# A second PSUM buffer for the projection of a state-space layer, and softplus, step size and dt*x one step further ahead

## What was changed

The projection x_ps and the transposed dt*x (d_ps) get two PSUM places each, in banks 4 and 6; transposes of other kinds then use bank 7 alone, but for two in the later stage. On TensorE the projection for step k+2 is issued ahead of the sums of step k-1, half of it ahead of the dt*x transpose. ScalarE does softplus for k+2 amid the decays of step k. VectorE computes the step size for k+2 behind scan 13 of step k (before: for k+1 behind scan 1); GpSimd's dt*x moves likewise. The B loads and the first part of the C loads are issued at the end of step 15, and C's second part behind the projection weights.

```diff
-    x_ps = ps[4][:, 0:TC]
+    x_ps = [ps[4][:, 0:TC], ps[6][:, 0:TC]]
+    d_ps = [ps[4][:, TC:2 * TC], ps[6][:, TC:2 * TC]]
     y_ps = ps[5][:, 0:TC]
-    d_ps = ps[5][:, TC:2 * TC]
-    m_ps = [ps[6], ps[7]]
+    def m_ps(key):
+        return ps[6] if key in (("q", NTB - 2, 0), ("q", NTB - 1, 0)) else ps[7]
...
 # sp_ssm
-            if dh == 0 and c >= 1:
-                sp_c_loads(e, c)
             if k + 3 < NK:
                 sp_wxt(e, k + 3)
+            if dh == 0 and c >= 1:
+                sp_c_load(e, c, 1)
...
             if dh == 14 and c + 1 < NCH:
                 sp_bc_store(e, c + 1)
+            if dh == 15 and c + 1 < NCH:
                 sp_b_loads(e, c + 1)
+                sp_c_load(e, c + 1, 0)
...
+    def act_early(e, k):
+        c, dh = divmod(k, ND)
+        if dh in (4, 5) and c >= 1:
+            act_evict(e, ("q", 2 * c - 6 + dh, 0))
+        if 8 <= dh <= 11 and c + 1 < NCH:
+            act_evict(e, ("x", c + 1, 2 * (dh - 8)))
...
 # act_ssm
-            for n in range(8, NST):
+            if k + 1 < NK:
+                act_dx_evict(e, k + 1)
+            for n in range(8, NST, 2):
                 act_decay(e, k, n)
+                act_decay(e, k, n + 1)
+                if n < 14 and k + 2 < NK:
+                    act_softplus(e, k + 2, (n - 8) // 2)
+                if n - 8 < NPE and k + 1 < NK:
+                    act_decay(e, k + 1, n - 8)
+                    act_decay(e, k + 1, n - 7)
+                if n == 10:
+                    act_early(e, k)
...
-            if k + 1 < NK:
-                act_dx_evict(e, k + 1)
-                for n in range(NPE):
-                    act_decay(e, k + 1, n)
             if k >= 1:
                 act_y(e, k - 1)
             act_rest(e, k)
...
             if not heavy:
                 act_slice(e, first, 0)
-            for step in range(3):
-                if k + 2 < NK:
-                    act_softplus(e, k + 2, step)
-                if k + 1 < NK and step < 2:
-                    act_decay(e, k + 1, NPE + 2 * step)
-                    act_decay(e, k + 1, NPE + 2 * step + 1)
+            if k + 1 < NK:
+                for n in range(NPE, 8):
+                    act_decay(e, k + 1, n)
...
 # dve, ssm
-                    if n == 1 and k + 1 < NK:
-                        step_size(k + 1)
+                    if n == 13 and k + 2 < NK:
+                        step_size(k + 2)
...
 # pool
+        pool_dx(e, 1)
         for k in range(NK):
-            if k + 1 < NK:
-                pool_dx(e, k + 1)
             pool_hc(e, k)
             if k + 1 < NK:
                 for g in range(NGU):
                     if g == 2:
+                        if k + 2 < NK:
+                            pool_dx(e, k + 2)
                         e.wait_ge(s_hc, k + 1)
                     pool_u(e, k + 1, g)
...
 # pe_ssm
         for k in range(NK):
             c, dh = divmod(k, ND)
-            if k >= 1:
-                pe_ysum(e, k - 1)
+            if k + 2 < NK:
+                pe_xproj(e, k + 2, 0)
             if k + 1 < NK:
                 pe_dx(e, k + 1)
+            if k + 2 < NK:
+                pe_xproj(e, k + 2, 1)
...
+            if k >= 1:
+                pe_ysum(e, k - 1)
...
-            if k + 2 < NK:
-                pe_xproj(e, k + 2)
             if k + 1 < NK:
                 pe_u(e, k + 1)
```

More of the change, by code:

```diff
@@ L310, in build_nc @@
     first_of[NK] = at
+    a_order = [(0, n) for n in range(8)]
+    for k in range(NK):
+        for n in range(8, NST, 2):
+            a_order += [(k, n), (k, n + 1)]
+            if n - 8 < NPE and k + 1 < NK:
+                a_order += [(k + 1, n - 8), (k + 1, n - 7)]
+        if k + 1 < NK:
+            a_order += [(k + 1, n) for n in range(NPE, 8)]
+    a_at = {kn: i + 1 for i, kn in enumerate(a_order)}
     def w_src(m, i):
@@ L372, in sp_b_loads, with sp_c_load @@
                         ).then_inc(s_bl[g], 16)
[L374 to L384, removed]
+    def sp_c_load(e, c, part):
+        if part == 0:
+            if c >= 1:
+                e.wait_ge(s_hcp, c * ND)
+            lo, hi = 0, NPC * TC
+        else:
+            if c >= 1:
+                e.wait_ge(s_hc, c * ND)
+            lo, hi = NPC * TC, NST * TC
+        e.dma_start(out=cbf[:, lo:hi],
+                    in_=bc_h[c, 4096 + lo:4096 + hi].partition_broadcast(128)
+                    ).then_inc(s_cl[part], 16)
     def sp_r1_store(e, tb):
@@ L402, in sp_ssm @@
         sp_b_loads(e, 0)
-        sp_c_loads(e, 0)
+        sp_c_load(e, 0, 0)
+        sp_c_load(e, 0, 1)
         sp_wxt(e, 2)
@@ L585, in act_evict @@
         i = misc[key]
-        src = m_ps[i % 2]
+        src = m_ps(key)
         e.wait_ge(s_mt, i + 1)
@@ L627, in act_y @@
         e.wait_ge(s_ys, k + 1)
-        e.wait_ge(s_dT, min(k + 3, NK))
         if dh == 0 and c >= 1:
@@ L649, in act_softplus @@
                 e.wait_ge(s_dt, k - 1)
-            e.activation(out=sp_, in_=x_ps, func=AF.Abs).then_inc(s_ab, 1)
+            e.activation(out=sp_, in_=x_ps[k % 2], func=AF.Abs).then_inc(s_ab, 1)
         elif step == 1:
@@ L677, in act_dx_evict @@
             e.wait_ge(s_uq, NPE // 2 * (k - 1))
-        e.activation(out=dxq[k % 2], in_=d_ps, func=AF.Copy).then_inc(s_de, 1)
+        e.activation(out=dxq[k % 2], in_=d_ps[k % 2], func=AF.Copy).then_inc(s_de, 1)
     def act_dxx(e, k):
@@ L693, in act_rest @@
         if dh == 4 and c >= 1:
-            act_evict(e, ("q", 2 * c - 2, 0))
             act_evict(e, ("q", 2 * c - 2, 1))
@@ L697, in act_rest @@
         if dh == 5 and c >= 1:
-            act_evict(e, ("q", 2 * c - 1, 0))
             act_evict(e, ("q", 2 * c - 1, 1))
@@ L704, in act_rest @@
         if 8 <= dh <= 11 and c + 1 < NCH:
-            act_evict(e, ("x", c + 1, 2 * (dh - 8)))
             act_evict(e, ("x", c + 1, 2 * (dh - 8) + 1))
@@ L739, in act_ssm @@
         act_evict(e, ("bt", 0))
-        for step in range(3):
-            act_softplus(e, 0, step)
+        for k in range(2):
+            for step in range(3):
+                act_softplus(e, k, step)
         e.wait_ge(s_an, 1)
@@ L747, in act_ssm @@
         act_dxx(e, 0)
-        for step in range(3):
-            act_softplus(e, 1, step)
         for k in range(NK):
@@ L752, in act_ssm @@
             first, end = first_of[k], first_of[k + 1]
-            for n in range(8, NST):
+            if k + 1 < NK:
+                act_dx_evict(e, k + 1)
+            for n in range(8, NST, 2):
                 act_decay(e, k, n)
+                act_decay(e, k, n + 1)
+                if n < 14 and k + 2 < NK:
+                    act_softplus(e, k + 2, (n - 8) // 2)
+                if n - 8 < NPE and k + 1 < NK:
+                    act_decay(e, k + 1, n - 8)
+                    act_decay(e, k + 1, n - 7)
+                if n == 10:
+                    act_early(e, k)
+                if n == 10 and (dh in (1, 2) and c >= 1 or dh == 7 and c + 1 < NCH):
+                    rstd_of(e, kr, 0, 2, epsc if dh != 2 else eps2c)
+                    kr += 1
                 if n == 12 and dh == 2 and c >= 1:
                     act_y_first(e, c)
-                if n == 11 and (dh in (1, 2) and c >= 1 or dh == 7 and c + 1 < NCH):
-                    rstd_of(e, kr, 0, 2, epsc if dh != 2 else eps2c)
-                    kr += 1
-            if k + 1 < NK:
-                act_dx_evict(e, k + 1)
-                for n in range(NPE):
-                    act_decay(e, k + 1, n)
             if k >= 1:
@@ L954, in step_size @@
             if k >= 2:
-                e.wait_ge(s_a, 16 * (k - 1))
+                e.wait_ge(s_a, a_at[(k - 2, NST - 1)])
                 e.wait_ge(s_dtx, k - 1)
-            e.scalar_tensor_tensor(out=dtb[k % 2], in0=x_ps, scalar=0.0,
+            e.scalar_tensor_tensor(out=dtb[k % 2], in0=x_ps[k % 2], scalar=0.0,
                                    in1=spt[k % 2], op0=ALU.max, op1=ALU.add).then_inc(s_dt, 1)
@@ L973, in ssm @@
             step_size(0)
+            step_size(1)
             for k in range(NK):
@@ L998, in ssm @@
                             e.wait_ge(s_u, NGU * k + (n - NPE) // 2 + 1)
-                        e.wait_ge(s_a, g + 2)
+                        e.wait_ge(s_a, a_at[(k, n + 1)])
                     if n < NPE:
@@ L1216, in pe_misc @@
         i = misc[key]
-        dst = m_ps[i % 2]
-        if i >= 2:
+        dst = m_ps(key)
+        if key[0] == "q" and key[1] in late:
             e.wait_ge(s_me, i - 1)
+        elif i >= 1:
+            e.wait_ge(s_me, i)
         if key[0] == "x":
@@ L1250, in pe_bc @@
         i = misc[("bc", c)]
-        dst = m_ps[i % 2]
+        dst = m_ps(("bc", c))
         if half == 0:
-            if i >= 2:
-                e.wait_ge(s_me, i - 1)
+            if i >= 1:
+                e.wait_ge(s_me, i)
             evicted(e, ("x", c, 7))
@@ L1264, in pe_dx @@
         e.wait_ge(s_dtx, k + 1)
-        if k >= 1:
-            e.wait_ge(s_de, k)
         for tb in range(2):
```

(38 more changed lines are left out.)

## What the kernel has to compute

```python
# x: (8, 2048, 2048); per core one (2048, 2048)
def attn(x):                       # state-space layer, N = 16 states
    x_proj = einsum('bld,ed->ble', x, W_xproj)
    dt = softplus(x_proj[..., :2048])
    B_ssm, C_ssm = x_proj[..., 2048:2064], x_proj[..., 2064:2080]
    A = -exp(A_log)
    def step(h, t):
        h = exp(dt_t * A) * h + dt_t * B_t * x_t
        y_t = sum_n(h * C_t) + D * x_t
x = x + layernorm(attn(layernorm(x)))
x = x + layernorm(bitlinear(gelu(bitlinear(layernorm(x), w1, b1)), w2, b2))
# bitlinear: layer norm, rows rounded to 8 bits, weights to -1, 0, 1
```

## Baseline

| | |
|---|---|
| median of 3 runs | 4360.38 us (4354.49 to 4432.2) |
| profiled execution, its time | 4370.05 us |
| profiled execution, its span (core 3, the slowest of 4328.3 to 4368.5) | 4368.5 us |
| PE busy | 3916.0 us (90%) |
| DVE busy | 3052.0 us (70%) |
| ACT busy | 2383.3 us (55%) |
| POOL busy | 1583.3 us (36%) |
| mean granted TensorE clock, cores 0 to 7 | 0.896 to 0.926 |

### One profiled run, no edit

How to read it: one execution, slowest core, us unless ns; L and a number is a source line. 1 busy time by engine, 2 the same in 40 slices (tenths; PEclk the granted TensorE clock), 3 DMA queues, 4 the chain that set the end, 5 groups by cost and what they waited for, 6 DMA issues and landing times.

```text
span 4368.5 us, 64785 instructions; the slowest of 8 cores (4328.3 to 4368.5 us)
## 1 busy us (share of the span) xinstructions
PE 3916.0 (90%) x19732; PEld 2656.4 (61%) x19732; DVE 3052.0 (70%) x4404; ACT 2383.3 (55%) x4117; POOL 1583.3 (36%) x1188
## 2 busy tenths in 40 slices
PE   7997897886877978979979799999997899999998
PEld 5886776776766867868768444444443444444444
DVE  4988879878988888888889787777777233333332
ACT  5776766867867767767677346666642111111110
POOL 3765666665766666666667100000000000000000
PEclk9887888788988887887878899999999999999999
DMA  5665664454554544546646546667754333233331
GB/s 184 213 203 188 212 217 145 157 184 157 165 168 142 168 162 159 165 163 218 239 159 227 190 148 206 199 214 224 231 165 160 130 107 106 88 115 106 106 108 43
DMA packets 169479, 725.43 MB, mean 166 GB/s; under 512 B 18992, under 2 KB 27824, under 8 KB 114480
## 3 DMA queue, kind: packets, MB, share of 16 engines
q1 hardware_dynamic: 164528, 687.72, 47.6%
q0 software_dynamic: 4608, 33.56, 2.1%
HBM read 587.77 MB, written 133.43 MB: 165 GB/s over the span
## 4 chain that ended last, share of the span: by engine, by line
PE 64%; DVE 18%; issue 7%; DMA 5%; ACT 3%; POOL 1%; SPq 1%; DVEq 1%; ACTq 0%; POOLq 0%
PE pb L1388 20%; PE pb L1408 18%; PE pb L1297 14%; DVE hbf L1006 7%; PE pb L1313 5%; PE pb L1283 3%; DMA cbf<-bc_s 2%; DVE bnst L876 2%; DMA xq_s<-xqs 2%; PE pb L1257 1%; PE pb L1366 1%; DVE hbf L1024 1%; POOL ub L1175 1%; DVE tok L930 1%; DVE res L1141 1%
## 5 line engine op out<-in xcount | busy, mean ns | idle before, releaser
L1175 POOL TENSOR_TENSOR ub<-dxt,bbf 128x512 f32<-128x512 f32 x768 | 1015.2, 1351 | 457.8 <-DVE hbf L1024 406.7
L1297 PE MATMUL pb<-xlt,wxt 128*128 128x256 f32 x4096 | 1106.1, 438 | 2.2 <-DVE dtb L957 2.2
L1297 PEld LDWEIGHTS pb<-xlt,wxt 128*128 128x128 f32 x4096 | 905.9, 224 | 166.3 <-issue 9.4
L1006 DVE TENSOR_TENSOR_SCAN hbf<-pb,hst,ub 128x256 f32<-128x256 f32 x1536 | 999.8, 724 | 7.2 <-ACT pb L671 3.9
L1388 PE MATMUL pb<-w1s,xq1t 128*128 128x512 fp8e4 x4096 | 889.3, 380 | 18.0 <-DMA w1s<-wq_s 18.0
L1408 PE MATMUL pb<-w2s,xq2t 128*128 128x512 fp8e4 x4096 | 905.3, 379 | 0.0
L671 ACT ACTIVATE pb<-dtb,appT 128x256 f32<-128x256 f32 x1536 | 653.8, 465 | 248.7 <-DVE hbf L1006 248.2
L1388 PEld LDWEIGHTS pb<-w1s,xq1t 128*128 128x128 bf16 x4096 | 401.2, 98 | 501.3 <-issue 22.6
L1408 PEld LDWEIGHTS pb<-w2s,xq2t 128*128 128x128 bf16 x4096 | 396.1, 98 | 456.1 <-issue 2.0
L1313 PE MATMUL pb<-identT,hbf 128*128 128x128 f32 x4096 | 561.6, 300 | 62.5 <-DVE hbf L1024 61.1
L1313 PEld LDWEIGHTS pb<-identT,hbf 128*128 128x128 f32 x4096 | 529.0, 155 | 90.8 <-issue 79.5
(11 more groups left out here) (102 smaller groups left out, 3655.2 us busy)
## 6 DMA issues: line engine op xcount, KB each, us to landing
wxt<-wxpt SPq DMA_DIRECT2D x128, 1024.0 KB, 9.4
wsl<-w1t SPq DMA_DIRECT2D x128, 1024.0 KB, 6.9
wsl<-w2t SPq DMA_DIRECT2D x64, 1024.0 KB, 6.0
g_s<-gb SPq DMA_DIRECT2D x256, 256.0 KB, 2.5
gp<-w2t SPq DMA_DIRECT2D x128, 512.0 KB, 4.2
gp<-g_s SPq DMA_DIRECT2D x128, 512.0 KB, 4.4
tok<-x SPq DMA_DIRECT2D x32, 1024.0 KB, 13.5
r_s<-tok SPq DMA_DIRECT2D x16, 1024.0 KB, 13.1
```

The lines of the kernel that those rows point to most:

```text
L1006: e.tensor_tensor_scan(out=h[:, n * TC:(n + 1) * TC], data0=decay, data1=gain, initial=hst[:, dh * NST + n:dh * NST + n + 1], op0=ALU.mult ...
L1175: e.tensor_mul(ub[:, 2 * g * TC:2 * (g + 1) * TC].rearrange("p (n t) -> p n t", n=2), dxt[k % 2].unsqueeze(1).to_broadcast([128, 2, TC]), ...
L1297: mm = e.matmul(x_ps, wxt[k % 2][:, dc * 128:(dc + 1) * 128], xlt[c % 2][:, dc * TC:(dc + 1) * TC], start=(dc == 0), stop=(dc == ND - 1))
```

## Forecast, written ahead of the run

In the state-space stage, TensorE's own work and waits between TensorE and VectorE were taken to alternate as limits. Removable waits of 48 us, less a third, gave 4,360 - 32 = 4,328 us, range 4,262 to 4,400.

## Measured

Run time went up by 1.7%.

The changed kernel is slower by 1.7%: ratio 1.0173 to the kernel before, 95% interval 1.0139 to 1.0206, about 75 us, where 32 us less had been forecast. The range of 4,262 to 4,400 us did not hold it either. In four of its six executions, the profiled one among them, one die or both ran longer at a lower granted clock (median of all six 4554.41 us); the other two took 4414.05 and 4430.52 us.

A forecast was written before the change was run, and what follows sets the result against it.

The forecast's parts named there:

- the last two come from transfers and I expect them to stay: State-space stage: VectorE's waits for softplus, 87.6 us, and for C, 50.6 us, were expected to remain despite later loads.
- The strongest way to the other side: Later B and C loads and mid-decay waits cost 96 + 64 us less 48, about 4,470; slower by over 2%: 0.12.
- The gain of 48 us, less a third: Per chunk, 4 us of VectorE's wait for the PE's u and 2 for softplus vanish; a third off for mid-decay stalls.
- TensorE's own work bounds the last half of a chunk: Roughly 110 us of each state-space chunk is bound by TensorE, about 15.3 us a step, 16.3 with x transposes.
- the stretch stays: The TensorE-bound stretch, roughly 110 us of each chunk, keeps its time because the change removes none of its work.

## Afterwards

### Why the prediction was wrong

The forecast was 32 us less; measured were about 75 us more (ratio 1.0173, interval 1.0139 to 1.0206).

**The main cause of the loss is the later issue of the B loads.** The change moved them from the end of step 14 of a chunk to the end of step 15. With them alone moved back the ratio was 1.0064 (1.0040 to 1.0089), 1.1% better. With the new order of the B and C loads alone, in the kernel before, it was 1.0090 (1.0061 to 1.0119). GpSimd's wait for B was 15.3 us before, 137.0 in the changed kernel, 129.9 with the load order alone and 8.6 with B moved back. The step that opens a chunk went from 22.4 to 29.5 us and back to 21.9 (core 5, as all waits and steps here).

**The step that failed: "the last two come from transfers and I expect them to stay".** It spoke of VectorE's waits for softplus and for C, and under it fell the later loads. The prediction saw that the B loads go out later, and gave this no time in its sum, as if what is waited for at a chunk's start only changed its name. It was a term of about 47 us (1.1% of 4,350). VectorE's wait for C did go (54.5 us to none), but what B costs was not set off by it: in the changed kernel one late block stops GpSimd for 17.64 us, VectorE for 7.11, TensorE for 12.26 and ScalarE for 12.94, since dt*x now stands behind the products with B on GpSimd. The other 28 us or so stand where a gain of 32 had been forecast. The slack could have been read off ahead: before, the B loads went out 0.3 to 7.1 us ahead of the start of the chunk's last product with C, beside which GpSimd already wants them; B goes out behind weight loads whose buffers ScalarE releases at the end of a step, so at the end of step 15 it goes out when the next chunk's first scans begin.

**The strongest way to the other side named this mechanism**, at 12 us a chunk for the loads and the waits amid the decays plus 0.5 us in every step, 4,470 us in all. The loads cost 7.1 us in the opening step; the 0.5 us in every step were not found: steps 8 to 14 together took 111.2 us after and 111.9 before.

**The gain of 48 us, less a third, failed as well.** It was read from VectorE's waits for the PE's u and for softplus. These were read on the slowest core, where the first came to 122.1 us; on core 5 it was 62.0, and that for softplus 85.5. Both went from VectorE's list, and the wait for decays rose from 32.3 to 205.5 us. With softplus put back at the end of the step, and the projection still ahead of the sums, the wait for decays was 4.1 us, that for softplus 160.8, and the ratio 1.0079 (1.0049 to 1.0110). A wait that goes from one name to another is no gain. What stands behind both is not fully settled. Two waits are shown that the new order brings, though not what each adds to the time: TensorE waits for projection weights, 67.0 us in the changed kernel, 96.8 with B moved back, and 124.6 with softplus put back, because it now reaches the projection before its block has landed; and the transpose of dt*x for the next step stands behind half of a projection for the step after it. At the start, with softplus and PSUM banks for the first transposes as before, VectorE stood 11.07 us behind these two.

**That TensorE's own work bounds the last half of a chunk held only where the granted clock was low.** A chunk has 16 steps, 0 to 15; the prediction took about 15.3 us of TensorE work a step, 16.3 with transposes of x, from a window at a clock of 0.81, for every chunk. On core 5 the light steps 10 to 12 before took 16.3 us with TensorE busy throughout in the two chunks where the clock was 0.81, and there the forecast that the stretch stays is right: such a step took 16.28 us before and 16.26 after. In four other chunks the clock was 1.00, and TensorE was busy 13.6 to 13.7 us of 15.0, so something else held the step, and a gain was open. It did not come: steps 10 and 11 of one chunk at 1.00 took 30.05 us together before and 29.93 after. That the stretch stayed is right, and for the chunks at 1.00 it is luck. Averaged over the seven later chunks and over both clocks, steps 10, 12, 13 and 14 together gained 3.8 us a chunk (65.6 to 61.8), and steps 8, 9 and 11 lost 3.1 (46.3 to 49.4); TensorE's work also moved between them. Step 8 was filled by ScalarE, busy 15.21 us of 15.36 in one chunk before and 16.27 of 16.42 after. The prediction's chunk of about 309 us was also too long: 2,440/8 is 305, and the trace it was read from has 301.5; nothing in its sum hangs on that.

**The 0.6% that remains with B moved back is not fully explained.** Two things are seen. One is the start: the first product with C came at 87 to 91 us in place of 70 to 73, where the transposes of x use a single PSUM bank and softplus for step 1 stands ahead of the first decays. With both undone it came at 79 to 83 us, and the end of the state-space stage 13.3 us earlier on average over the cores, but 8.8 later on core 5. The other is VectorE's own work. From the start of the last product with C of the first chunk to that of the last, on core 5, us:

```
                     length    VectorE busy   idle
before               2065.4    1788.7         276.7
changed kernel       2134.5    1804.8         329.7
B moved back         2079.0    1812.5         266.5
```

With B moved back VectorE waits 10.2 us less than before, and is busy 23.8 us longer: the B diagonals take 25.7 us in place of 9.5, the scans 1195.7 in place of 1183.8, the copies of the state 32.8 in place of 26.1 (these overlap in part). The prediction took this work as fixed. But with the start as before and the diagonals fast again the ratio was 1.0022 (0.9978 to 1.0066), which can be told neither from none nor from 1.0064, and the time that the diagonals gave back became idle time. How the 0.6% divide is open. What an earlier issue of the projection weights would bring was not tried.

### What to carry to other kernels

Price each moved transfer by itself: when it is issued against when its first reader needs it, in the step where that happens, even if the change is about something else. Before counting a wait as gain, ask what the waiter would wait for next; here three waits of VectorE vanished, and its long waits summed to 267.4 us in place of 234.3. Read TensorE's load at the clock of each stretch before calling it the limit: the same step was full at 0.81 and had 1.3 us to spare at 1.00. An operation put ahead in an engine's order brings its own waits to everything behind it, so it needs its inputs that much sooner.

### What the runs showed of the hardware

VectorE's building of the B diagonals, 128x1024 f32 from two inputs in SBUF, took 1.20 us when no GpSimd instruction ran beside it, and 4.28 us when it began just behind GpSimd's product with C. One such pair in the changed kernel, core 5:

```profile
617.72 3.45 POOL L1211 TENSOR_TENSOR hbf<-hbf,cbf 128x1536 f32<-128x1536 f32 x1
...
617.97 4.29 DVE L985 TENSOR_TENSOR diag<-bts,identT 128x1024 f32<-128x1024 f32 x1
```

It ends at 622.26 us, 1.09 us behind the end of GpSimd's product at 621.17: it ran as if it had begun when the other ended. On cores 0, 3 and 5 of all the kernels here, wherever it began in a GpSimd product, 0.2 to 3.1 us behind its start, it ended 1.08 or 1.09 us behind its end. The Trainium skill, SBUF — State Buffer, section "SBUF: two separate sides", calls the port pair that the two engines share an "exclusive lock", so that a VectorE operation with two SBUF inputs, when second, waits for the whole GpSimd instruction; by that rule, the trace agrees.

The other order costs GpSimd instead. In the kernel before, at five of the seven chunk ends on core 0 and on core 5, the diagonals began 0.1 us ahead of the product; they took 1.20 us, and the product 4.40 in place of 3.45:

```profile
609.76 1.20 DVE L964 TENSOR_TENSOR diag<-bts,identT 128x1024 f32<-128x1024 f32 x1
...
609.88 4.40 POOL L1189 TENSOR_TENSOR hbf<-hbf,cbf 128x1536 f32<-128x1536 f32 x1
```

The scans that take the decay from PSUM kept their time beside GpSimd: in the kernel before, on core 5, 725 ns on average with a GpSimd instruction running throughout and 723 with none.
